# Softmax normalisation of a latent attention moved from VectorE to one GpSimd product per unit

## What was changed

VectorE keeps the reciprocal of the row sums and no longer multiplies. GpSimd multiplies the whole 128 x 512 unit in one instruction, with the two reciprocals of each partition broadcast along the 256 columns of their half. GpSimd's list of a pair is now: eight products in order, the two rotary additions of the next pair after the products of units 2 and 5, and the weight copies after the eighth. The other engines' lists are the same.

```diff
             def norm(n, u):
                 dve.wait_ge(S["e_ex"], n + 1)
                 dve.reciprocal(rec[:, u % 4, :], sums[:, u % 4, :]).then_inc(S["e_n"], 1)
-                dve.wait_ge(S["e_n"], n + 1)
-                for s in range(2):
-                    c = slice(s * SEQ, (s + 1) * SEQ)
-                    ins = dve.tensor_scalar(E4[u % 4][:, c], E4[u % 4][:, c], rec[:, u % 4, s:s + 1], None, ALU.mult)
-                ins.then_inc(S["e_nd"], 1)
...
-            with pool.Fori(0, PAIRS // 2 - 1) as r:
+
+            def norm(n, u):
+
+                pool.wait_ge(S["e_n"], n + 1)
+                e = E4[u % 4].rearrange("p (s n) -> p s n", s=2)
+                pool.tensor_tensor(e, e, rec[:, u % 4, :].unsqueeze(2).broadcast_to([P, 2, SEQ]), ALU.mult).then_inc(S["e_nd"], 1)
+
+            def body(p, par, look, load):
+                for u in range(8):
+                    norm(8 * p + u, u)
+                    if look and u in (2, 5):
+                        add(p + 1, 1 - par, u // 3)
+                if load:
+                    weights(p + 2, par)
+
+            body(0, 0, True, True)
+            with pool.Fori(0, PAIRS // 2 - 2) as r:
                 for x in range(2):
-                    add(2 * r + 1 + x, 1 - x, 0)
-                    add(2 * r + 1 + x, 1 - x, 1)
-                    weights(2 * r + 2 + x, x)
-            add(PAIRS - 1, 1, 0)
-            add(PAIRS - 1, 1, 1)
+                    body(2 * r + 1 + x, 1 - x, True, True)
+            body(PAIRS - 3, 1, True, True)
+            body(PAIRS - 2, 0, True, False)
+            body(PAIRS - 1, 1, False, False)
```

## The program it belongs to

```python
kv_c = kv @ W_kvc
q_c = q @ W_dq
q_nope = (q_c @ W_uq).reshape(b, lq, H, HD).transpose(0, 2, 1, 3)
q_rope = (q_c @ W_qr).reshape(b, lq, H, R).transpose(0, 2, 1, 3)
...
q_rope = _rope(q_rope, lq)
k_rope = _rope(k_rope, lk)
scores = (einsum('bhqd,bkhd->bhqk', q_nope, k_nope) + einsum('bhqr,bkr->bhqk', q_rope, k_rope)) * scale
good = (k_ids <= qs) & (k_ids >= qs - LOOKBACK)
scores = jnp.where(good[:, None, :, :], scores, NEG)
attn = jax.nn.softmax(scores, axis=-1)
out = einsum('bhqk,bkhd->bqhd', attn, v).reshape(b, lq, H * HD)
return out @ W_o
```

## Where the time went without the edit

| | kernel before |
|---|---|
| median of 3 runs | 1029.13 us |
| profiled execution, own time | 1028.88 us |
| its span in the trace | 1027.0 us |
| TensorE matmul busy, whole span | 939.0 us (91%) |
| VectorE busy | 676.6 us (66%) |
| ScalarE busy | 495.0 us (48%) |
| GpSimd busy | 198.3 us (19%) |
| mean granted clock of TensorE | 0.979 |

### One profiled run, no edit

How to read it: one execution, slowest core, us unless ns; L and a number is a source line. 1 busy time by engine, 2 the same in 40 slices (tenths; PEclk the granted TensorE clock), 3 DMA queues, 4 the chain that set the end, 5 groups by cost and what they waited for, 6 DMA issues and landing times.

```text
span 1027.0 us, 15699 instructions
## 1 busy us (share of the span) xinstructions
PE 939.0 (91%) x4480; PEld 604.8 (59%) x4480; DVE 676.6 (66%) x2301; ACT 495.0 (48%) x1578; POOL 198.3 (19%) x319
## 2 busy tenths in 40 slices
PE   5898888888869999999999999999888888999996
PEld 3444444444634867777777687885555555585553
DVE  3999999998876444545454545124777777536775
ACT  2788777775534134444444444003666666514221
POOL 1433344440120173000000000113222222020000
PEclk9999999998969999999999999999999999999998
DMA  9400000000020000101010100002000000000000
GB/s 322 172 11 0 10 0 10 0 0 1 22 82 1 1 16 16 32 15 31 15 31 15 31 15 0 1 1 103 1 1 0 0 0 0 1 1 1 6 16 21
DMA packets 8917, 25.69 MB, mean 25 GB/s; under 512 B 1872, under 2 KB 4304, under 8 KB 8016
## 3 DMA queue, kind: packets, MB, share of 16 engines
q1 hardware_dynamic: 8880, 25.24, 7.3%
HBM read 24.18 MB, written 1.05 MB: 25 GB/s over the span
## 4 chain that ended last, share of the span: by engine, by line
PE 66%; DVE 22%; issue 8%; DVEq 1%; ACT 1%; DMA 1%; POOL 1%; SPq 0%; POOLq 0%; ACTq 0%
PE bank L838 11%; PE bank L1275 7%; PE bank L844 6%; PE bank L884 5%; DVE nmax L561 4%; PE bank L1051 3%; PE bank L457 3%; PE bank L1075 3%; PE bank L1068 3%; PE bank L786 3%; PE bank L876 3%; PE bank L862 3%; PE bank L1039 2%; PE bank L776 2%; PE bank L1059 2%
## 5 line engine op out<-in xcount | busy, mean ns | idle before, releaser
L838 PE MATMUL bank<-xT,wD 128*128 128x512 f32 x256 | 120.1, 593 | 1.1 <-ACT att L927 1.1
L286 POOL TENSOR_SCALAR vareps<-mv 128x1 f32<-128x1 f32 x48 | 13.4, 279 | 549.6 <-DVE mv L268 460.8
L987 DVE COPY big<-bank 128x256 f32 (+1 forms) x64 | 27.2, 425 | 103.5 <-PE bank L877 103.3
L934 ACT ACTIVATE E<-E,nmax 128x128 f32<-128x128 f32 (+1 forms) x128 | 57.1, 447 | 77.6 <-DVE nmax L970 77.6
L561 DVE TENSOR_REDUCE nmax<-bank 128x2 f32<-128x512 f32 x128 | 87.4, 683 | 6.6 <-PE bank L457 6.6
L516 ACT ACTIVATE csg<-bank,nmax 128x256 f32<-128x256 f32 x128 | 59.6, 470 | 37.7 <-DVE nmax L561 37.7
L1275 PE MATMUL bank<-big,xT 128*128 128x512 f32 x160 | 72.6, 596 | 0.0
L295 ACT COPY xT<-bank 128x256 f32<-128x256 f32 x32 | 11.9, 373 | 124.3 <-PE bank L241 124.3
L457 PE MATMUL bank<-att,PT 128*128 128x512 f32 x128 | 66.8, 609 | 4.0 <-POOL att L605 4.0
L950 ACT COPY PT<-bank 128x384 f32<-128x384 f32 x64 | 30.6, 478 | 78.1 <-PE bank L868 78.1
L457 PE MATMUL bank<-rope_t,PT 128*128 128x512 f32 x128 | 66.4, 600 | 0.9 <-issue 0.3
(11 more groups left out here) (221 smaller groups left out, 2144.8 us busy)
## 6 DMA issues: line engine op xcount, KB each, us to landing
wD<-in_wD SPq DMA_DIRECT2D x16, 384.0 KB, 3.0
big<-in_wF SPq DMA_DIRECT2D x1, 2560.0 KB, 8.6
big<-in_woE SPq DMA_DIRECT2D x1, 2048.0 KB, 18.1
woD<-in_woD SPq DMA_DIRECT2D x1, 2048.0 KB, 7.5
xT<-in_xT SPq DMA_DIRECT2D x1, 1024.0 KB, 4.8
wqk<-in_wqk SPq DMA_DIRECT2D x4, 256.0 KB, 2.7
woD<-in_ctxtok SPq DMA_DIRECT2D x2, 512.0 KB, 7.9
big<-in_ctxT SPq DMA_DIRECT2D x1, 1024.0 KB, 8.4
```

The source lines that it names most:

```text
L838: ins = pe.matmul(bk[:, :], wD[par][:, c % 2, k, :], xT[:, k, (c // 2) * 512:(c // 2) * 512 + 512], start=(k == 0), stop=(k == KD - 1))
L934: ins = act.activation(E2[b % 2][:, c], E2[b % 2][:, c], ACT.Exp, scale=-1.0, bias=nmax[:, b, s:s + 1], accum_out=sums[:, b, s:s + 1])
```

## Expected

The prediction took the latency from reciprocal to transpose in stage E as the bound. An estimated +0.8 us per pair over seven pairs, +5.6 us, and perhaps 1 us in the last; 1029 + 6 gave 1035 us, range 1018 to 1043.

## Measured

Run time stayed within half a per cent, up by 0.5%.

| | before | after |
|---|---|---|
| median of 16 runs each | 1026.47 us | 1032.29 us |
| lowest to highest | 1022.81 to 1030.21 us | 1028.31 to 1034.34 us |
| ratio | | 1.005, 95% interval 1.0036 to 1.0065 |
| span of the profiled execution | 1027.0 us | 1026.2 us |
| VectorE busy | 676.6 us | 618.9 us |

A forecast was written before the change was run, and what follows sets the result against it.

The forecast's parts named there:

- That VectorE's load is not the limit: Stage E: the latency from reciprocal to transpose sets the time, more than VectorE's load; 14.1 us of TensorE idle there.
- The gain at unit 5: Unit 5's way from reciprocal's end to transposes, 2.09 us with VectorE's stretched products, would become about 1.4 us.
- The loss at units 1, 3 and 7: Transposes of these units about 0.65 us later, as the product grows from 0.61 to 1.26 us.
- The queue behind the additions at unit 6: Unit 6 comes 3.8 us after unit 5, where TensorE has about 2.5 us of work; some 1.3 us lost.
- The balance: Net of gains and losses in stage E: +0.8 us per pair, an estimate, +5.6 us over seven pairs.
- The last pair: It has no projections to hide behind and may lose 1 us more.
- The strongest way to the other side: GpSimd's queue hides behind projections; stretched products vanish, 20 us at most, perhaps half shows: 1019 us; chance of faster 0.30.

## Afterwards

### Why the prediction was right, and where its terms were off

**The main cause.** The product on GpSimd lengthens the way from a unit's reciprocal to its transposes, and TensorE waits for exactly that way at about every second unit. The product takes 1.04 us where VectorE's two products took 0.61 us when undisturbed. In the last pair, which holds nothing else that changed, the way from the start of the reciprocal to the transposes went from 882.82 to 883.69, 0.87 us, to 880.75 to 882.08, 1.33 us: 0.46 us more. These are the lines, first before:

```profile
882.82 0.16 DVE L1167 RECIPROCAL rec<-sums 128x2 f32<-128x2 f32 x1
883.01 0.62 DVE L1171 TENSOR_SCALAR E<-E,rec 128x256 f32<-128x256 f32 x2
...
883.69 0.66 PE L1059 MATMUL bank<-ident,E 128*128 128x128 f32 x4 [0.50 <-DVE E L1171]
```

and after:

```profile
880.75 0.16 DVE L1167 RECIPROCAL rec<-sums 128x2 f32<-128x2 f32 x1
...
880.99 1.04 POOL L1242 TENSOR_TENSOR E<-E,rec 128x512 f32<-128x512 f32 x1 [1.81 <-DVE rec L1167]
...
882.08 0.66 PE L1059 MATMUL bank<-ident,E 128*128 128x128 f32 x4 [0.97 <-POOL E L1242]
```

The step from unit 0 to unit 1 there grew from 2.02 to 2.49 us. With the product halved to 0.61 us and all else left as it is in the changed kernel, the kernel took 1022.9 us instead of 1032.3 us; a pair took 22.96 us instead of 24.25 us. The old kernel with its products on VectorE hardly disturbed (GpSimd's additions cut to 16 columns) takes 22.87 us per pair, and the steps from unit 0 to 1 and from 2 to 3 are 2.75 and 2.22 us there, against 2.79 and 2.22 us with the halved product on GpSimd. So in these steps the length of the product counts and not the engine that multiplies. (The times of these two kernels, 1022.9 and 1018.9 us, differ by more than their stages, 193.7 and 192.7 us: in their traces 2.8 us of the difference lie ahead of the stage.) Nor did GpSimd's longer work slow what VectorE kept: its row minimum takes 0.42 us and its copy of the values 0.42 us in both kernels, the reciprocal 0.16 us, the rotary product 0.69 us.

**That VectorE's load is not the limit: right.** 57.7 us of VectorE's busy time went away and the time rose by 5.8 us. VectorE waits for TensorE's values in front of its copy, rotary product, row minimum and reciprocal, and this part of the chain stayed as it was: from the start of the copy to the end of unit 1's reciprocal pass 1.80 us in both kernels (809.36 to 811.16 before, 807.63 to 809.43 after).

**The gain at unit 5: right in kind, larger than forecast.** The prediction saw that VectorE's products stretched to 2.02 us while GpSimd added, and put unit 5's way from reciprocal to transposes at 2.09 before and 1.4 us after. It became 1.17 us, and the step from unit 4 to 5 fell from 4.14 to 3.20 us. Unit 2, whose products were stretched as well, gave only 0.11 us (3.44 to 3.33): the step takes 3.33 us in all the changed kernels and in the old one with short additions, so something else bounds it there. With the additions cut to 16 columns in the old kernel, and the products left on VectorE, the pair fell from 23.76 to 22.87 us and the kernel from 1027.1 to 1018.9 us: 0.89 us per pair is what the disturbance had cost. Both products of a stretched unit end 0.15 us after an addition of GpSimd ends, in all 14 such units of the old kernel's trace; the second one of unit 5, for instance, at 799.11 + 2.02 = 801.13 us, the second addition at 799.72 + 1.26 = 800.98 us:

```profile
799.72 1.26 POOL L1233 TENSOR_TENSOR att<-rope_t 64x512 f32<-64x512 f32 x1
```

The Trainium skill ("SBUF — State Buffer", section "Who interferes with whom") says that a tensor_scalar of VectorE in a 2-port mode and a GpSimd instruction block each other whole, rather than share; the stretch from 0.61 to 2.02 us beside two additions of 1.26 us, the ends just behind theirs, and the fall to 0.87 us beside short ones agree with that. In which mode the products ran, no trace shows.

**The loss at units 1, 3 and 7: right in kind, over-sized.** The forecast was 0.65 us each, since the product was priced like an addition of 512 columns, 1.26 us. It took 1.04 us. The steps 0-1 and 2-3 grew by 0.46 and 0.39 us. Unit 7's loss cannot be told from that of unit 6.

**The queue behind the additions at unit 6: seen, but its worth was wrong.** Unit 6's product has to wait until GpSimd has finished the two additions that follow unit 5's product; the prediction put this at a loss of 1.3 us. The step 5-6 did grow by 1.30 us, from 2.47 to 3.77 us. But with the second addition moved away from it that step fell to 2.62 us and the next rose from 1.47 to 2.61 us, and the pair stayed at 24.24 against 24.25 us. Unit 7 had to wait for its own reciprocal and product anyway; the queue only took place beside that wait. The delays of units 6 and 7 were two bounds on the same stretch and had been added as though they followed each other: 1.3 + 0.65 us, where the way from unit 5 to unit 7 grew by 5.24 - 4.61 = 0.63 us.

**The balance, and luck in it.** The prediction's own terms for a pair, three losses of 0.65 us and one of 1.3 us against a gain of 0.7 us at unit 5, add up to +2.55 us; it put +0.8 us, called an estimate, and did not show what takes off the rest. Seven pairs at +2.55 us would have been +18 us. Forecast were thus +0.8 us per pair and +1 us in the last; measured +0.49 us per pair, 3.4 us in seven, and +1.86 us in the last. The last pair was under-sized: all four of its odd units wait for the product, 4 x 0.47 = 1.9 us. The two misses offset each other, and +6 us was forecast against +5.8 us. The direction and the mechanism were worked out; that the size came so near is luck.

**In one sum.** From the old kernel, taking away the disturbance gives -0.89 us per pair; from there to the changed kernel it is 24.25 - 22.87 = +1.38 us, of which 1.29 us went away again when the product was halved to 0.61 us. What is left is +0.49 us.

The strongest way to the other side, that the relief from the stretched products (up to 20 us) would outweigh all, failed in its size: the disturbance was worth about 0.9 x 7 = 6 us in all by the trace (8.1 us by the timed runs), and the longer product took more than that back.

### What to carry to other kernels

Before work is moved from a busy engine to an idle one, look at whether the engine's load or the length of the instruction stands on the path: here a product that is 0.43 us longer, on an engine that had been busy 19% of the time, cost more than 57.7 us of freed VectorE time brought. Two delays that fall into the same stretch are not to be added; taking the visible queue away won nothing in the stage, since the second bound lay right behind it. And where two engines disturb each other, price the disturbance by itself (here by shortening the other engine's instructions): it tells how much a move that only ends the disturbance can win.

### What the runs showed of the hardware that was not expected

GpSimd's tensor-by-tensor product with one operand broadcast along the columns is faster than its addition of two full operands: 1.04 us for 512 columns and 0.61 us for 256, so (1.04 - 0.61) / 256 = 1.7 ns per column; the addition took 1.26 us for 512 columns and 0.214 to 0.218 us for 16, so 2.1 ns per column. That the broadcast operand makes the difference is not shown: the product also multiplies instead of adding, writes over its input, and works on 128 partitions instead of 64. The Trainium skill ("GPSIMD Engine Reference", section 4.1, Engine selection) advises against two-input elementwise work on GpSimd as about twice as slow as VectorE. Here it was 1.04 against 0.61 us, 1.7 times, though not for the same instruction: VectorE's two products each read one tensor and one factor per partition. The 0.43 us between them is what made the kernel slower.
